# Layer-1 scores of the first stream from natural-order keys and eight masked query copies

### What does this kernel compute?

```python
def _mha(q_in, k_in, v_in, mask, Wq, bq, Wk, bk, Wv, bv, Wo, bo):
    ...
    q = (q_in @ Wq + bq).reshape(Bsz, Sq, N_HEADS, dk).transpose(0, 2, 1, 3)
    k = (k_in @ Wk + bk).reshape(Bsz, Sk, N_HEADS, dk).transpose(0, 2, 1, 3)
    v = (v_in @ Wv + bv).reshape(Bsz, Sk, N_HEADS, dk).transpose(0, 2, 1, 3)
    scores = jnp.einsum('bhqd,bhkd->bhqk', q, k) / math.sqrt(dk)
    scores = jnp.where(mask == 0, jnp.float32(-1000000000.0), scores)
    attn = jax.nn.softmax(scores, axis=-1)
    ctx = jnp.einsum('bhqk,bhkd->bhqd', attn, v)
    ctx = ctx.transpose(0, 2, 1, 3).reshape(Bsz, Sq, D)
    return ctx @ Wo + bo
...
x = norm(x + self_attention(x)); x = norm(x + cross_attention(x, ctx)); x = norm(x + ffn(x))
```

### What does the change do?

Stream 0 (`own_path`) no longer uses the stack at all. All 16 heads of it use the keys as the projection leaves them: the features stay in natural order, rows 0 to 63 hold heads 0 to 7 and rows 64 to 127 heads 8 to 15, and VectorE makes eight copies of q, of which copy `k` keeps the rows of heads `k` and `k + 8`. A unit is now heads `u` and `u + 8`, two float32 products of 64 rows each in two banks. The bf16 parts, now for k and for stream 1's q only, are made by ScalarE (first part) and GpSimd (the two others), each part of q is saved to DRAM by itself, and the stack is read in whole-width pieces. The ten masked copies of k for each attention are gone. Before the turn that starts layer 1 stand eight float32 products of the identity with itself, whose result nobody reads (`busy`). The order of the heads in the weights, the values and the output follows.

```diff
-            + [("back", b, "m0")] + norm(b, "X") + [("turn", b, None), ("k", b, 1), ("q", b, 1), ("v", b, 1),
-               ("heads", b, 0), ("split", b, "qk"), ("base", b, "sa")])
+            + [("back", b, "m0")] + norm(b, "X") + [("busy", b, 8), ("turn", b, None), ("k", b, 1), ("q", b, 1), ("v", b, 1),
+               ("split", b, "k"), ("split", 1, "q"), ("base", b, "sa")])
...
-        run[1:1] = [("heads", ALL, 1)]
     return (run + [("turn_a", b, None), ("out", b, 1)] + norm(b, "X1", 0)
-            + [("turn", b, None), ("q", b, 2), ("split", b, "q"), ("base", b, "ca")] + units(2, b)
+            + [("turn", b, None), ("q", b, 2)] + ([] if own_path(b) else [("split", b, "q")]) + [("base", b, "ca")] + units(2, b)
...
+        q_own_head = sb("q_own_head", [P, HG, P])
...
+        OWN_BANKS = ((R[0], H[1]), (H[0], Y))
...
-        def own_rows_of_keys(eng, a, head):
-            return eng.tensor_scalar(k_heads[a][:, head, :], k_full[a][:, :], col[:, COL_HEAD + head:COL_HEAD + head + 1], None,
-                                     ALU.mult)
-
-        def score_bank(m):
-            return SCORE_BANKS[m % 2]
+        def score_place(b, m, j):
+
+            if own_path(b):
+                return OWN_BANKS[m % 2][j], 0
+            return SCORE_BANKS[m % 2], SEQ * j
+
+        def unit_head(u, j):
+
+            return HG * j + u
...
-            def save_q(run, count, b):
-
-                sp.wait_ge(q_split, count)
-                n = P * width(b)
-                dst = bass.AP(tensor=q_dram.tensor, offset=run * PARTS * P * SEQ, ap=[[width(b), P], [n, PARTS], [1, width(b)]])
-                sp.dma_start(dst, q_parts[:, :, P * tiles(b)[0]:P * (tiles(b)[-1] + 1)]).then_inc(q_saved[run], 16)
+            def save_q(run):
+
+                n = HEADS * P
+                for j, ready in enumerate((q_high, q_mid, q_split)):
+                    sp.wait_ge(ready, run + 1)
+                    dst = bass.AP(tensor=q_dram.tensor, offset=run * PARTS * P * SEQ + j * DH * n, ap=[[P, HEADS], [n, DH], [1, P]])
+                    sp.dma_start(dst, q_parts[:, j, :]).then_inc(q_saved[run], 16)
...
+            def stack_q(run):
+
+                sp.wait_ge(q_saved[run], 16 * PARTS)
+                n = HEADS * P
+                src = bass.AP(tensor=q_dram.tensor, offset=run * PARTS * P * SEQ, ap=[[n, PARTS * DH], [1, n]])
+                for copy in range(PARTS):
+
+                    load(q_half[copy:STACK:PARTS, :, :].rearrange("p h t -> p (h t)"), src, q_stacked[run])
...
+                if kind == "split" and arg == "k":
+                    save_k(k_runs)
+                    k_runs += 1
+                    if k_of[-1] == 2:
+                        stack_k(k_runs - 1, 2)
+                if kind == "split" and arg == "q":
+                    save_q(q_runs)
+                    if k_of[-1] == 1 and q_runs == 0:
+                        stack_k(k_runs - 1, 1)
+                    stack_q(q_runs)
+                    q_runs += 1
...
+            def split(n, full, parts, res, high, rest, mid, done):
+
+                g.wait_ge(high, n + 1)
+                t.done(g.tensor_tensor(res[:, :], full[:, :], parts[:, 0, :], ALU.subtract), rest)
+                t.settle(rest)
+                t.done(g.tensor_copy(parts[:, 1, :], res[:, :]), mid)
+                t.settle(mid)
+                t.done(g.tensor_tensor(parts[:, 2, :], res[:, :], parts[:, 1, :], ALU.subtract), done)
...
-                if kind == "heads" and arg == 0:
-
-                    g.wait_ge(k_whole[2], 1)
-                    g.wait_ge(moe[0]["down"], CLUMPS0)
-                    for head in range(2 * WHOLE):
-                        t.done(own_rows_of_keys(g, 2, head), heads_ready[2])
+                if kind == "k":
+                    keys = k_full[arg]
+                    keys_ready = k_whole[arg]
+                if kind == "split" and arg == "k":
+                    g.wait_ge(keys_ready, 1)
+                    split(n_of["k"], keys, k_parts, k_res, k_high, k_rest, k_mid, k_split)
+                    n_of["k"] += 1
+                if kind == "split" and arg == "q":
+                    g.wait_ge(q_whole, n_of["q"] + 1)
+                    split(n_of["q"], q_full, q_parts, q_res, q_high, q_rest, q_mid, q_split)
+                    n_of["q"] += 1
...
+            def high(full, parts, saved, whole, ready):
+
+
                 for before in saved:
                     act.wait_ge(*before)
-                t.done(act.activation(cols_of(parts[:, 0, :], b), src[:, 0:width(b)], ACT.Identity,
-                                      bias=col[:, c + a:c + a + 1]), ready)
+                t.settle(whole)
+                t.done(act.activation(parts[:, 0, :], full[:, :], ACT.Copy), ready)
...
+                if kind == "q" and b != 0:
+
+                    act.wait_ge(q_proj, arg)
+                    if arg == 2:
+                        act.wait_ge(q_split, 1)
+                    t.done(act.activation(q_full[:, :], Y[:, 0:P], ACT.Identity,
+                                          bias=col[:, COL_BQ + arg:COL_BQ + arg + 1]), q_whole)
+                    high(q_full, q_parts, [(q_saved[0], 16 * PARTS)] if arg == 2 else [], q_whole, q_high)
...
+                    high(k_full[arg], k_parts, [(k_saved[n - 1], 16 * PARTS)] if n else [], k_whole[arg], k_high)
...
-                pe.matmul(Y[:, 0:width(b)], wa_s[:, W_Q[a], :], cols_of(xT, b), start=True, stop=True).then_inc(q_proj, 1)
-                read_by(Y, (q_high, n + 1), (q_rest, n + 1))
+                if b != 1:
+                    free(M)
+                    pe.matmul(M[:, 0:P], wa_s[:, W_Q[a], :], xT[:, 0:P], start=True, stop=True).then_inc(q_own_proj, 1)
+                    read_by(M, (q_own, HG * a))
+                if b != 0:
+                    free(Y)
+                    pe.matmul(Y[:, 0:P], wa_s[:, W_Q[a], :], xT[:, P:], start=True, stop=True).then_inc(q_proj, 1)
+                    read_by(Y, (q_whole, a))
...
+            def busy(n):
+
+                free(M)
+                for _ in range(n):
+                    pe.matmul(M[:, 0:P], idt[:, :], idt[:, :], start=True, stop=True)
...
-                if whole(a, b, u):
-
-                    pe.wait_ge(q_whole, a)
-                    pe.wait_ge(heads_ready[a], 2 * u + 2)
-                if u == (WHOLE if whole(a, b, 0) else 0):
-
-                    pe.wait_ge(q_stacked[TILES * (a - 1) + b], 16)
-                    for half in range(u > 0, 2):
-                        pe.wait_ge(k_stacked[a - 1][half], 16 * PARTS)
+                if u == 0:
+                    if own_path(b):
+                        pe.wait_ge(k_whole[a], 1)
+                    else:
+                        pe.wait_ge(q_stacked[a - 1], 16 * PARTS)
+                        pe.wait_ge(k_stacked[a - 1], 16 * PARTS)
+                if u == 2:
                     pe.wait_ge(v_ready, vs)
                 if u < unit_count(a):
-                    bank_ = score_bank(m)
-                    free(bank_)
+                    if own_path(b):
+                        pe.wait_ge(q_own, HG * (a - 1) + u + 1)
                     for j in range(2):
-                        lo, hi = score_cols(j)
-                        head = 2 * u + j
-                        q = q_half[:, b, head, :]
-                        k = k_stack[:, a - 1, head, :]
-                        if whole(a, b, u):
-                            q, k = q_full[:, 0:P], k_heads[a][:, head, :]
-                        ins = pe.matmul(bank_[:, lo:hi], q, k, start=True, stop=True)
-                    ins.then_inc(qk, 1)
-                    read_by(bank_, (scored, 2 * (m + 1)))
+                        bank_, lo = score_place(b, m, j)
+                        head = unit_head(u, j)
+                        if own_path(b):
+                            mine = slice(HG * DH * j, HG * DH * (j + 1))
+                            q, k = q_own_head[mine, u, :], k_full[a][mine, :]
+                        else:
+                            q, k = q_half[:, head, :], k_stack[:, a - 1, head, :]
+                        if own_path(b) or j == 0:
+                            free(bank_)
+                        pe.matmul(bank_[:, lo:lo + SEQ], q, k, start=True, stop=True).then_inc(qk, 1)
+                        read_by(bank_, (scored, 2 * m + j + 1))
...
-            def split(b, what, q_n, q_a, k_n, k_a):
-
-                todo = []
-                if "k" in what:
-                    todo.append((k_high, k_n, K_BANKS[k_a], COL_BK + k_a, k_parts, k_res, k_rest, k_mid, k_split))
-                if "q" in what:
-                    todo.append((q_high, q_n, Y, COL_BQ + q_a, q_parts, q_res, q_rest, vec, q_split))
-                for high, n, src, c, parts, res, rest, _, _ in todo:
-                    v.wait_ge(high, n + 1)
-                    t.done(v.scalar_tensor_tensor(out=cols_of(res, b), in0=src[:, 0:width(b)], scalar=col[:, c:c + 1],
```

(133 more changed lines are left out.)

### What does the profiler show before the change?

The page is one execution under the profiler, slowest core; times in us unless marked ns, Lnnn a source line. Parts: engine busy times, 40 slices in busy tenths (PEclk is TensorE's granted clock), DMA queues, the critical chain, the costliest instruction groups (busy, mean ns, idle before and its releaser), DMA issues.

```text
span 181.6 us, 4455 instructions; the slowest of 8 cores (177.8 to 181.6 us)
## 1 busy us (share of the span) xinstructions
PE 145.4 (80%) x1644; PEld 117.1 (64%) x1644; DVE 110.8 (61%) x445; ACT 96.2 (53%) x254; POOL 27.0 (15%) x51
## 2 busy tenths in 40 slices
PE   0699997896589999993859899888768783986864
PEld 0375665775477899992648666667546662975754
DVE  1373555444353462554396979767948847789573
ACT  2333456364185645301415999658869924439640
POOL 6300011100300000006950000000000000004351
PEclk9999999999966999998586999999999998589999
DMA  5899999450000000000016400011110000000000
GB/s 130 195 295 327 311 312 339 152 134 2 0 4 0 0 4 0 0 0 0 7 40 150 115 4 0 0 27 26 36 51 4 0 4 2 0 0 5 16 0 14
DMA packets 7205, 12.28 MB, mean 68 GB/s; under 512 B 2368, under 2 KB 5216, under 8 KB 7056
## 3 DMA queue, kind: packets, MB, share of 16 engines
q1 hardware_dynamic: 6896, 11.79, 22.2%
q10 hardware_dynamic: 288, 0.21, 0.4%
HBM read 11.08 MB, written 0.92 MB: 66 GB/s over the span
## 4 chain that ended last, share of the span: by engine, by line
PE 54%; DVE 20%; ACT 11%; issue 7%; DMA 5%; POOL 0%; DVEq 0%; ACTq 0%
PE bank L1154 8%; PE bank L1142 7%; PE bank L961 5%; ACT soft L735 4%; PE bank L1045 4%; PE bank L1057 4%; PE bank L971 3%; PE bank L1196 3%; DVE soft L1442 2%; PE bank L1073 2%; DMA xs<-x_in 2%; DMA q_half<-q_dram 2%; PE bank L985 2%; PE bank L862 2%; PE bank L1213 2%
## 5 line engine op out<-in xcount | busy, mean ns | idle before, releaser
L735 ACT ACTIVATE soft<-soft,nmax 128x256 f32<-128x256 f32 x64 | 28.1, 499 | 10.1 <-DVE nmax L1442 9.6
L1442 DVE CUSTOM_DVE_ANT_0 soft<-bank,mbias 128x256 f32<-128x256 f32 x64 | 23.9, 418 | 5.8 <-PE bank L1045 5.7
L1057 PE MATMUL bank<-idt,soft 128*128 128x128 f32 x128 | 20.2, 282 | 1.6 <-ACT soft L735 1.4
L703 ACT ACTIVATE soft<-hid,nmax 128x160 f32<-128x160 f32 (+7 forms) x32 | 10.6, 403 | 15.7 <-DVE nmax L1411 13.8
L1057 PEld LDWEIGHTS bank<-idt,soft 128*128 128x128 f32 x128 | 14.9, 144 | 5.6 <-ACT soft L735 3.8
L1142 PE MATMUL bank<-xT,w_s 128*128 128x256 f32 (+1 forms) x64 | 16.0, 407 | 0.8 <-ACT hid L751 0.8
L1411 DVE CUSTOM_DVE_ANT_0 hid<-bank,shift_bias 128x160 f32<-128x160 f32 (+7 forms) x32 | 7.9, 303 | 11.4 <-PE bank L971 11.4
L1142 PEld LDWEIGHTS bank<-xT,w_s 128*128 128x128 f32 x64 | 12.5, 224 | 2.7 <-issue 1.1
L436 POOL TENSOR_SCALAR w_s<-k_full,col 128x256 f32<-128x256 f32 x10 | 9.1, 931 | 33.0 <-PE bank L1154 33.0
L1045 PE MATMUL bank<-w_s,q_full 128*128 128x256 f32 x40 | 12.4, 448 | 2.0 <-DVE w_s L436 1.9
L651 ACT ACTIVATE lnv<-mv,eps 128x1 f32<-128x1 f32 (+1 forms) x12 | 3.5, 292 | 18.7 <-DVE mv L1314 18.4
(11 more groups left out here) (186 smaller groups left out, 298.7 us busy)
## 6 DMA issues: line engine op xcount, KB each, us to landing
w_s<-w_in SPq DMA_DIRECT2D x8, 512.0 KB, 11.5
wm_s<-wm_in SPq DMA_DIRECT2D x1, 1728.0 KB, 19.2
k_stack<-k_dram SPq DMA_DIRECT2D x12, 96.0 KB
row<-rows_in SPq DMA_DIRECT2D x1, 640.0 KB, 9.5
q_half<-q_dram SPq DMA_DIRECT2D x2, 288.0 KB
wf_s<-wf_in SPq DMA_DIRECT2D x1, 512.0 KB, 17.8
wa_s<-wa_in SPq DMA_DIRECT2D x1, 384.0 KB, 15.6
k_dram<-k_parts SPq DMA_DIRECT2D x6, 64.0 KB
```

Source lines behind the costliest of these rows:

```text
L703: t.done(act.activation(p0_s[:, k, 0:w], sc0[:, k, 0:w], ACT.Exp, bias=nmax0[:, k:k + 1], scale=-1.0), pair_exped)
L735: t.done(act.activation(p_s[:, m % 3, lo:hi], sc_s[:, m % 3, lo:hi], ACT.Exp, bias=nmax[:, m % HEADS, j:j + 1], scale=-1.0), exped)
L1057: ins = pe.transpose(bank_[:, to:to + P], p_s[:, e % 3, lo:lo + P], idt[:, :])
L1442: t.done(v.tensor_tensor_reduce(sc_s[:, m % 3, lo:hi], score_bank(m)[:, lo:hi], add, -SCALE, BIG, ALU.add, ALU.min, nmax[:, m % HEADS, j:j ...
```

### How long did it take before?

| what | value |
|---|---|
| time, median of 3 | 184.03 us |
| the profiled execution's own time | 183.44 us |
| span of its slowest core (core 1) | 181.6 us |
| mean granted clock of core 1 | 0.934 |
| PE busy | 145.4 us (80%) |
| DVE busy | 110.8 us (61%) |
| ACT busy | 96.2 us (53%) |
| POOL busy | 27.0 us (15%) |
| chain that ended last, by engine | PE 54%, DVE 20%, ACT 11%, issue 7%, DMA 5% |

### Faster or slower?

Change in run time: +2.4%.

The changed kernel takes 188.7 us (median of 4, 187.64 to 188.98) against 184.08 us; the ratio is 1.0237, with a 95% interval of 1.0196 to 1.0278. Measured again on another chip the ratio was 1.0149 (1.0057 to 1.0242). It is slower, and the forecast was faster.

A forecast was written before the change was run, and what follows sets the result against it. Layer 1's first score pass was taken to wait on VectorE's k copies and splits, with PE's clock low. From 184.0 us, less 3.3, 1 and 0.9, plus 0.5 and 1, came 180.3 us, range 177.2 to 183.4.

The forecast's parts named there:

- The first score pass comes 3.3 us earlier: Layer 1's start: with k copies and splits off VectorE, stream 0's first score pass comes near 90.7 us, 3.3 us earlier.
- the forecast for both together: Layer 1's start: 3.3 us from the earlier first score pass and 1 us from the clock held up.
- The eight extra products are worth 1 us: Before layer 1: eight extra products hold PE's clock up for some of the first units, gaining 1 us.
- Two 64-row products overlap, so a pair is cheap; if they don't, the kernel is slower: Stream 0's scores: two 64-row products should overlap on PE like layer 0's 32-row ones; otherwise the kernel ends near 187 us.
- The road to a slower kernel that the prediction named: Stream 0's scores: no overlap, 0.47 us per head, near 187 us; no own chance, slower by over 2% had 0.06.
- A q copy costs half of a 256-column one, 2 us per attention: VectorE: eight 128x128 q copies, each about half as long as a 0.48 us 128x256 copy, 2 us per attention.
- GpSimd is twice as slow, so its split loses time: Splits of k, then q: GpSimd takes twice VectorE's time, so the interlocked streams lose 0.5 us.
- the longer path: Second attention: the q path ahead of the 3.87 us return grows by about 1 us.
- A lighter VectorE in the first attention gives 0.9 us: First attention: less work on VectorE gives 0.9 us beyond the earlier start.
- no earlier: Stream 1's operands land no earlier than in the kernel before, as GpSimd splits k, then q; 0.5 us lost.
- The second attention costs 1 us: Second attention: q path about 1 us longer, VectorE has 2 us of copies for 1 us of split; 1 us in all.

### Why was the prediction wrong?

The prediction was 180.3 us, faster than the 184.0 us before; 188.7 us was measured.

The main cause of the slowdown: in the second attention, stream 0's q is projected into bank M of PSUM, and VectorE makes all eight masked copies from there, 2.65 us in one piece. The next product in PE's fixed order, the turn (a transpose) of stream 1's self-attention output, writes M too and has to wait for the last copy. With that one projection moved to bank Y, and the same copies made, the kernel took 0.9992 of the time before (0.9951 to 1.0034), where the change as it is took 1.0237 (1.0196 to 1.0278), and 1.0149 (1.0057 to 1.0242) on another chip. Side by side on that other chip, the kernel with bank Y and with q's stack read back in one transfer took 0.9969 (0.9929 to 1.0009); with the one transfer but bank M it took 1.0129 (1.0067 to 1.0191), on the chip where bank Y alone took 0.9992. With the copies of that attention left out altogether the ratio was 0.9955 (0.9857 to 1.0053), not clear of the ratio with bank Y. So the held bank weighs most, and what VectorE's load adds is small beside it.

The timeline of the changed kernel, core 5:

```profile
115.04 0.22 DVE L1455 TENSOR_TENSOR as_<-bank,rsum 128x64 f32<-128x64 f32 x1
...
115.91 2.64 DVE L1349 TENSOR_SCALAR q_own_head<-bank,col 128x128 f32<-128x128 f32 x8 [0.65 <-PE bank L869]
...
118.69 0.45 PE L860 MATMUL bank<-idt,as_ 128*128 128x128 f32 x1 [2.83 <-DVE q_own_head L1349]
...
119.07 1.23 PE L1055 MATMUL bank<-k_full,q_own_head 64*128 64x256 f32 x4
```

The same place in the kernel before, core 5:

```profile
115.74 0.22 DVE L1460 TENSOR_TENSOR as_<-bank,rsum 128x64 f32<-128x64 f32 x1
...
116.11 0.30 PE L862 MATMUL bank<-idt,as_ 128*128 128x128 f32 x1 [0.36 <-DVE as_ L1460]
...
116.25 1.09 PE L1045 MATMUL bank<-w_s,q_full 128*128 128x256 f32 x4
```

From the start of the last step on the self-attention output (`as_`) to its turn it was 0.37 us (116.11 less 115.74), and is 3.65 us (118.69 less 115.04). Stream 0's own scores stand behind the turn in PE's order and are held up as well, though their first copy was long made. The page "PSUM — Partial Sum Buffer" of the Trainium skill, in "PSUM bank collisions raise a hardware error", says that PSUM is to be guarded by bank and quadrant, because two engines at one of them at once is an error; so this wait can't just be dropped, and a free bank is the way out. The run with bank Y bears that out: the idle time ahead of the turn is 0.43 us there.

Point by point:

- "The first score pass comes 3.3 us earlier." Right in kind: from layer 0's end to the first score pass it is 5.9 us instead of 10.3 (means of the eight cores), and 7.5 us without the identity products. So the lighter VectorE gives 2.8 us there and the clock the rest; the forecast for both together was 4.3 us, and 4.4 came.
- "The eight extra products are worth 1 us." At layer 1's start they are worth 1.5 us. In the whole kernel nothing of it could be measured: with them left out the ratio was 1.0193 (1.0119 to 1.0266).
- "Two 64-row products overlap, so a pair is cheap; if they don't, the kernel is slower." They do: at full clock (core 5) the two products of a pair start within 0.01 us of each other (at 124.13 us), and so do the second of the two pieces in which PE runs each float32 product (at 124.45 us). The pair takes 0.70 us in the timeline, where two heads with 128 rows took 1.03 us (at 120.52 us in the kernel before): a third less and not half, as such a piece starts 0.32 us after the one before it, where it was 0.22 us. The road to a slower kernel that the prediction named was not the one taken. The page "TensorEngine Tiling (Array Packing)" of the Trainium skill says under "Gotcha 1: PSUM Pressure" that row tiles raise the demand for PSUM banks, as they write to different ones. Here the pairs take four banks where two served before, Y among them; but M, the bank that was held, isn't one of the four, and Y was free enough for the projection in the run that put it there.
- "A q copy costs half of a 256-column one, 2 us per attention." Eight took 2.65 us, 0.33 us each: a third more than forecast, and not what decided.
- "GpSimd is twice as slow, so its split loses time." Its 128x128 steps took 0.44, 0.30 and 0.43 us, against 0.36, 0.24 and 0.30 us on VectorE before: 0.3 us more. More came from three issues in place of one: on core 5 the last save and the return are 6.5 us of chain (from 128.60, the end of the last part, to 135.10), and were 5.7 us (from 124.35 to 130.07). From stream 1's second q projection to its scores it is 9.2 us instead of 8.0 (means of the eight cores), about the 1 us that the prediction gave to the longer path; read back in one transfer it was 8.7 us.
- "A lighter VectorE in the first attention gives 0.9 us." It gave nothing: from the first score pass to the turn it is 25.6 us before and 25.6 us with bank Y. PE still waited for q to come back from DRAM: on core 5 until 100.92 us, 17.7 us behind the end of layer 0, where it was 97.74 us before, 16.4 us behind it. So q landed later and not "no earlier".
- "The second attention costs 1 us." This is the step that failed. It counted the copies as VectorE work and the longer q path, and never asked which bank the copies read and what else writes it. Measured on the means of the eight cores, the stretches around the second attention cost 7.4 us: 3.4 up to the turn, 1.3 to stream 1's projection, 1.2 to its scores, 1.5 to the last score pass. With bank Y the 3.4 us up to the turn are gone (25.6 us from the first score pass, as before), but the rest is not: the three later stretches take 7.6, 9.6 and 10.6 us, where they took 5.9, 8.0 and 9.6 us. So even with a free bank this stage costs 4.3 us and not 1 us, which is the larger part of why that kernel is no faster than the kernel before.
- A part of that, never thought of, is the clock falling a second time. After the stop PE works at half clock: in the window from 120 to 125 us core 2 has a granted clock of 0.50 and PE busy all of the time, where it was 1.00 before. In the stretches of 4 us that start 28 and 32 us after the first score pass, all eight cores were at 1.00 before; the changed kernel has 0.50 to 0.64 in the first and 0.52 to 0.95 in the second. The page "TensorE: Matmul & The Clock Gate" of the Trainium skill describes in "HAM oscillation — how this bites in real kernels" how PE, having waited for data, starts the next piece of work throttled; the trace agrees, with 1.30 us busy of 5 ahead of the fall. But the stop isn't the only way to such a fall: with bank Y four of the eight cores still fall, to 0.50 to 0.64, in the second of those stretches. That run also gives a price: from the turn to stream 1's second-attention scores those four cores take 17.7 us, the four that stay at 1.00 there take 16.7 us, and before it was 13.9 us. So the fall costs about 1.0 us there, and 2.8 us are lost without it: about 1.3 us to the copies on VectorE (from the turn to stream 1's projection it is 7.31 us, against 6.05 us with the copies left out, each at full clock), and 1.4 us between that projection and the scores, which stay with the copies left out (9.4 us) and so belong to the longer way of q. In the changed kernel, where all eight cores fall, clock and stop were not separated.

The sum: 4.4 us won at the start of layer 1, 7.4 us lost after it and 1.3 us in layer 0 make 4.3 us, and the mean span of the cores went from 179.4 to 183.7 us. The 1.3 us in layer 0 stay open. They go with the clock: in the profile of the kernel before, five of the eight cores had a granted clock of 1.00 throughout layer 0 from 20 us on, in that of the changed kernel one, and in the profiles of its second measurement and of the five edited kernels at most two. In all seven of these layer 0 took 83.1 to 84.2 us, against 81.8. Part of that may be chance in the one profile of the kernel before: its mean span is 179.4 us, where that kernel's executions on the two other chips have means of 181.1 and 180.5 us.

### What carries over to other kernels?

When an engine takes over more reads of one PSUM result, price the time for which the bank is held, and look down PE's fixed order for the next product that writes this bank; it stops there with all that stands behind it, whether that needs the result or not. Read a result that many small operations need from a bank that nobody asks for soon (or copy it out once, which wasn't tried here). A stop of PE can cost more than its length, as the clock may fall behind it. And a fix that frees the bank gives back only the wait: what the copies cost the engine that makes them stays.

### What did the runs show of the hardware?

- A stop of PE of 2.8 us, in a stretch of 5 us with PE busy for 1.30 us (core 2), was followed by 5 us at the 1.2 GHz level with PE busy throughout. All eight cores fell so in the changed kernel; with the stop gone four of them still did, a few us later.
- Two 64-row float32 products of 256 columns in two banks started within 0.01 us of each other and took 0.70 us as a pair, against 1.03 us for two of 128 rows.
- A cheap filling of an idle stretch (1.95 us of identity products on core 5) raised the clock where it was wanted, from 0.67 to 1.00 at the projections of layer 1's start, and won 1.5 us there; the kernel's time didn't move with it (1.0193 without them, 1.0237 and 1.0149 with them).
